# Layer 0 of a cross network as high and low float32r parts, with its products spread over a group

**Trace summary.** How to read it: one execution, slowest core, us unless ns; L and a number is a source line. 1 busy time by engine, 2 the same in 40 slices (tenths; PEclk the granted TensorE clock), 3 DMA queues, 4 the chain that set the end, 5 groups by cost and what they waited for, 6 DMA issues and landing times.

```text
span 671.8 us, 10383 instructions
## 1 busy us (share of the span) xinstructions
PE 652.2 (97%) x2906; PEld 499.1 (74%) x2906; DVE 512.8 (76%) x1330; ACT 460.8 (69%) x1604; POOL 461.5 (69%) x437
## 2 busy tenths in 40 slices
PE   4899999999999999999999999999999999999998
PEld 3576768677797777768688686867779777777877
DVE  4389888889836788888883689888984678888880
ACT  3275869687745777869583595968774577786971
POOL 6788797978754587878783469797865468644540
PEclk9899999999999999999999999999999999999999
DMA  7528824050310321414140040504032032130000
GB/s 188 138 66 236 228 45 138 9 137 11 102 45 3 100 48 48 99 23 124 20 127 7 20 122 8 140 8 137 12 96 52 2 99 49 48 98 0 1 0 1
DMA packets 45967, 47.64 MB, mean 71 GB/s; under 512 B 17686, under 2 KB 30213, under 8 KB 45782
## 3 DMA queue, kind: packets, MB, share of 16 engines
q1 hardware_dynamic: 39279, 43.15, 23.1%
q0 software_dynamic: 5664, 1.38, 2.6%
q10 hardware_dynamic: 967, 2.46, 1.3%
HBM read 40.40 MB, written 5.24 MB: 68 GB/s over the span
## 4 chain that ended last, share of the span: by engine, by line
PE 93%; DMA 3%; SPq 1%; ACT 1%; POOL 1%; DVE 1%; issue 1%; ACTq 0%
PE ring L625 21%; PE ring L626 21%; PE ring L627 21%; PE cur_ps L664 14%; PE aux L683 5%; PE aux L677 5%; PE aux L695 2%; PE aux L643 1%; PE aux L700 1%; DMA eg<-tables,idx 1%; POOL eg L327 1%; PE cur_ps L652 1%; SPq L257 1%; DMA x_by_field<-eg 1%; DMA z<-x_by_field 1%
## 5 line engine op out<-in xcount | busy, mean ns | idle before, releaser
L373 ACT ACTIVATE prod<-ring,xr 128x128 f32<-128x128 f32 x1472 | 413.7, 375 | 128.5 <-PE ring L627 119.1
L522 DVE SCALAR_TENSOR_TENSOR prod<-ring,xr,prod 128x128 f32<-128x128 f32 x1024 | 285.9, 343 | 108.6 <-PE ring L627 87.8
L625 PE MATMUL ring<-w1hi,chi 128*128 128x512 f32 (+1 forms) x640 | 304.5, 476 | 0.9 <-DVE clo L508 0.9
L626 PE MATMUL ring<-w1lo,chi 128*128 128x512 f32 (+1 forms) x640 | 249.6, 390 | 0.0
L627 PE MATMUL ring<-w1hi,clo 128*128 128x512 f32 (+1 forms) x640 | 249.6, 390 | 0.0
L327 POOL DMA_INDIRECT eg<-tables,idx x177 | 191.5, 1082 | 48.9 <-issue 48.1
L625 PEld LDWEIGHTS ring<-w1hi,chi 128*128 128x128 f32 x640 | 120.5, 188 | 49.6 <-issue 22.1
L626 PEld LDWEIGHTS ring<-w1lo,chi 128*128 128x128 f32 x640 | 121.0, 189 | 47.6 <-issue 21.6
L627 PEld LDWEIGHTS ring<-w1hi,clo 128*128 128x128 f32 x640 | 120.3, 188 | 25.9
L336 POOL TENSOR_TENSOR prod<-prod 128x512 f32<-128x512 f32 x64 | 94.5, 1477 | 51.6 <-DVE prod L522 51.5
L339 POOL TENSOR_TENSOR prod<-prod 128x512 f32<-128x512 f32 x64 | 88.2, 1379 | 43.0 <-DVE prod L522 39.2
(11 more groups left out here) (65 smaller groups left out, 238.1 us busy)
## 6 DMA issues: line engine op xcount, KB each, us to landing
z<-x_by_field SPq DMA_DIRECT2D x105, 240.0 KB, 5.2
a<-x_by_field SPq DMA_DIRECT2D x15, 240.0 KB
x_by_field<-eg SPq DMA_DIRECT2D x30, 110.0 KB
eg<-tables,idx POOLq DMA_INDIRECT x177, 2.6
w_sb<-w SPq DMA_DIRECT2D x1, 2496.0 KB, 9.9
xbd<-xr SPq DMA_DIRECT2D x128, 10.0 KB
s_sb<-w ACTq DMA_DIRECT2D x3, 640.0 KB, 10.5
x_by_field<-eg SPq DMA_DIRECT2D x15, 100.0 KB
```

The costliest lines, as they stand in the source:

```text
L373: ins = nc.scalar.activation(prod[:, t % 2, FQ * k + i, :], bank(t, q)[:, i * H:(i + 1) * H], ACT.Copy, scale=xr[:, g % 2, n, f:f + 1])
L522: ins = nc.vector.scalar_tensor_tensor(out=v, in0=bank(t, q)[:, i * H:(i + 1) * H], scalar=xr[:, g % 2, n, f:f + 1], in1=v, op0=ALU.mult, ...
L625: nc.tensor.matmul(o, chi[:, g % 2, c], w1hi[:, w], start=True, stop=False)
L626: nc.tensor.matmul(o, chi[:, g % 2, c], w1lo[:, w], start=False, stop=False)
```

**Timings so far.**

| what | before |
|---|---|
| median of three runs (lowest to highest) | 673.8 us (672.1 to 673.96) |
| the profiled execution: its time, its span | 673.57 us, 671.8 us |
| TensorE busy, share of the span | 652.2 us, 97% |
| VectorE busy | 512.8 us, 76% |
| ScalarE busy | 460.8 us, 69% |
| GpSimd busy | 461.5 us, 69% |
| share of TensorE in the chain that ended last | 93% |
| of it, the float32 matmuls of `contract0` (L664) | 14% |
| products of pairs (L501) on VectorE, 60 pieces | 77.7 us, mean 1296 ns |
| VectorE busy from 340 to 380 us, a stretch with the top layers | 22.32 of 40 us |
| VectorE waiting for ring banks that TensorE fills | 87.8 us |
| granted TensorE clock from 300 to 340 us, share of full speed | 1.00 |

**Computes.**

```python
x0 = xk = e                                   # (512, 39, 16)
for W in (f0, f1, f2):                        # (39*39, 128), (128*39, 128), (128*39, 128)
    z = jnp.einsum('bfd,bgd->bfgd', x0, xk).reshape(b, f * g, d)
    xk = jnp.einsum('bpd,pm->bmd', z, W)
    outs.append(xk)
z = jnp.sum(jnp.concatenate(outs, axis=1), axis=-1)      # (512, 384)
h = jnp.concatenate([z, dense_ctx], axis=1)
h = jnp.maximum(h @ W_top1 + b_top1, 0.0)
h = jnp.maximum(h @ W_top2 + b_top2, 0.0)
y = h @ W_top3
```

**Modification.**

- Layer 0 of groups 1 to 15 uses float32r: ScalarE copies the weights and each product z to `w0hi` and `zhi`, VectorE subtracts to get `w0lo` and `zlo`, and TensorE makes three matmuls for each block in place of one. Group 0 stays in float32.
- Products, copies, subtractions and the matmuls of layer 0 are placed at other quarters of the group.
- The gathers of group 3 and later are issued a group ahead, in other portions.
- z has one buffer in place of two; the load of z waits for the subtractions of the group before.
- The sums of layer 1 (`s_sb`) have five places of one group each in place of two of four groups; the weights of layer 0 lie in the fifth at first. The samples of every second turn come in another order, which the host puts back.

```diff
-Z_AFTER = (6, 7, 8, 9)
+Z_AFTER, ZLO_AFTER = (0, 1, 4, 6), (2, 5, 8, 9)
+ZHI_AFTER = (2, 4, 8, 12)
-L0_AT = (20, 22, 23, 25, 26, 28, 29)
-CHI_AFTER, CLO_AFTER, SUM_AFTER = 18, 12, 14
+L0_AT = (13, 20, 22, 27, 28, 30, 31)
+CHI_AFTER, CLO_AFTER, SUM_AFTER = 19, 13, 14
...
-Z_AFTER_0 = (9, 10, 11, 12)
+Z_AFTER_0, ZLO_AFTER_0 = (8, 9, 10, 11), (10, 11, 12, 13)
+ZHI_AFTER_0 = (15, 16, 17, 18)
-L0_AT_0 = (27, 29, 30, 32, 33, 35, 36)
-CHI_AFTER_0, CLO_AFTER_0, SUM_AFTER_0 = 21, 14, 15
+L0_AT_0 = (28, 30, 31, 33, 34, 36, 37)
+CHI_AFTER_0, CLO_AFTER_0, SUM_AFTER_0 = 22, 15, 15
...
-    if g == 0:
-        some = ((2, range(0, 4)), (2, range(4, 8)), (2, range(8, SLOTS)), (3, range(0, 3)))[n]
-    else:
-        some = ((g + 2, range(3, 6)), (g + 2, range(6, 9)), (g + 2, range(9, SLOTS)), (g + 3, range(0, 3)))[n]
-    return some
+    def before(t):
+        g, n = divmod(t, GT)
+        return min(g, 2) * 15 + max(g - 2, 0) * SLOTS + n * (4 if g < 2 else 3)
+    return [(2 + i // SLOTS, i % SLOTS) for i in range(before(t), before(t + 1)) if 2 + i // SLOTS < NG]
...
-        s_sb = sb("s_sb", [P, 2, F1, P])
+        s_sb = sb("s_sb", [P, TG + 1, F1, GB])
...
-        z = sb("z", [KP, 2, NJ, GC])
+        z = sb("z", [KP, NJ, GC])
+        zhi = sb("zhi", [KP, NJ, GC], F32R)
+        zlo = sb("zlo", [KP, NJ, GC], F32R)
+        w0hi = sb("w0hi", [KP, NJ * H], F32R)
+        w0lo = sb("w0lo", [KP, NJ * H], F32R)
...
-                if g >= 2:
-                    sp.wait_ge(l0_mm, piece(g - 2, len(pieces(g - 2)) - 1))
+                if g == 1:
+                    sp.wait_ge(l0_mm, piece(0, 1))
+                else:
+                    sp.wait_ge(zlo_done, (g - 1) * len(PAIRS))
                     sp.wait_ge(aux_mm, AUX["R" if g > 2 else "R half", g - 2] + 1)
...
+            def zhi_out(g, c):
+                lo, hi = PAIRS[c]
+                act.wait_ge(z_done, (g + 1) * len(PAIRS) + c + 1)
+                if g >= 2:
+                    act.wait_ge(l0_mm, piece(g - 1, 0))
+                nc.scalar.activation(zhi[:, lo:hi, :], z[:, lo:hi, :], ACT.Copy).then_inc(zhi_done, 1)
...
+            def zlo_out(g, c):
+                lo, hi = PAIRS[c]
+                dve.wait_ge(zhi_done, (g - 1) * len(PAIRS) + c + 1)
+                if g >= 2:
+                    dve.wait_ge(l0_mm, piece(g - 1, 0))
+                nc.vector.tensor_tensor(zlo[:, lo:hi, :], z[:, lo:hi, :], zhi[:, lo:hi, :].bitcast(F32),
+                                        ALU.subtract).then_inc(zlo_done, 1)
...
-                ins = nc.tensor.matmul(cur0_ps[:, :], w0_sb[:, j * H:(j + 1) * H], z[:, g % 2, j, :],
-                                       start=(j == 0), stop=(j == NJ - 1))
+                w = slice(j * H, (j + 1) * H)
+                pe.wait_ge(w0lo_done, 1)
+                pe.wait_ge(zlo_done, (g - 1) * len(PAIRS) + c + 1)
+                nc.tensor.matmul(cur0_ps[:, :], w0hi[:, w], zhi[:, j, :], start=(j == 0), stop=False)
+                nc.tensor.matmul(cur0_ps[:, :], w0lo[:, w], zhi[:, j, :], start=False, stop=False)
+                ins = nc.tensor.matmul(cur0_ps[:, :], w0hi[:, w], zlo[:, j, :], start=False, stop=(j == NJ - 1))
```

More of the change, by code:

```diff
@@ L79, in gathers @@
 def gathers(t):
-    g, n = divmod(t, GT)
-    if g == 0:
-        some = ((2, range(0, 4)), (2, range(4, 8)), (2, range(8, SLOTS)), (3, range(0, 3)))[n]
-    else:
-        some = ((g + 2, range(3, 6)), (g + 2, range(6, 9)), (g + 2, range(9, SLOTS)), (g + 3, range(0, 3)))[n]
-    return some
+    def before(t):
+        g, n = divmod(t, GT)
+        return min(g, 2) * 15 + max(g - 2, 0) * SLOTS + n * (4 if g < 2 else 3)
+    return [(2 + i // SLOTS, i % SLOTS) for i in range(before(t), before(t + 1)) if 2 + i // SLOTS < NG]
 def nth(g):
@@ L102, in piece, with place, batch_order @@
     return i + 1 if g == 0 else len(pieces(0)) + g
+def place(g):
+    turn, n = divmod(g, TG)
+    return turn * TG + (n if turn % 2 == 0 else (n - 1) % TG)
+def batch_order():
+    order = [0] * B
+    for g in range(NG):
+        order[place(g) * GB:(place(g) + 1) * GB] = range(g * GB, (g + 1) * GB)
+    return order
 def aux_order():
@@ L149, in build @@
         w0b_st = stage[0:KP, NJ * H:2 * NJ * H]
-        w0_sb = sb("w0_sb", [KP, NJ * H])
+        w0_sb = s_sb[0:KP, TG, :, :].rearrange("p f b -> p (f b)")[:, 0:NJ * H]
         ident = sb("ident", [KP, KP])
@@ L196, in build @@
         z_done = sem("z_done")
+        w0hi_done = sem("w0hi_done")
+        w0lo_done = sem("w0lo_done")
+        zhi_done = sem("zhi_done")
+        zlo_done = sem("zlo_done")
         l0_mm = sem("l0_mm")
@@ L223, in bank, with slot, of_turn @@
             return ring[:, (t * NQ + q) % NR, :]
-        def col(t):
-            return (t % (TG * GT)) * TB
+        def slot(g):
+            turn, n = divmod(g, TG)
+            return n if n or turn % 2 == 0 else TG
+        def of_turn(turn, f):
+            return s_sb[:, turn % 2:turn % 2 + TG, f, :]
         def x_first(g, lo, hi):
@@ L281, in _ @@
                         if h or j % 2 == 0:
-                            sp.dma_start(z[:, 0, j, lo:hi],
+                            sp.dma_start(z[:, j, lo:hi],
                                          x_dram[0, COPIES * j:COPIES * j + KP, lo:hi]).then_inc(half_b_in[h][c], 16)
@@ L298, in _ @@
                     for j in range(lo, hi):
-                        sp.dma_start(z[:, u, j, :], x_dram[g, COPIES * j:COPIES * j + KP, :]).then_inc(b_in[u][c], 16)
+                        sp.dma_start(z[:, j, :], x_dram[g, COPIES * j:COPIES * j + KP, :]).then_inc(b_in[u][c], 16)
                 samples_apart(g)
@@ L319, in gather @@
                 u = g % 2
[L320 to L324, removed]
-                for s in some:
+                for s in some:
+                    if s == 0 and g == 2:
+                        pool.wait_ge(half_out[0], COPIES * 16)
+                        pool.wait_ge(half_out[1], COPIES * 16)
+                    elif s == 0 and g > 2:
+                        pool.wait_ge(x_out, (g - 2) * COPIES * 16)
                     c = slots(g)[s]
@@ L361, in _ @@
                 early_sums(t)
-                if gathers(t)[0] < NG:
-                    gather(*gathers(t))
+                for g, s in gathers(t):
+                    gather(g, [s])
                 if t < NT - 1:
@@ L400, in s_out @@
                 act.wait_ge(aux_mm, AUX["S", t] + 1)
-                nc.scalar.activation(s_sb[:, t // (TG * GT) % 2, :, col(t):col(t) + TB],
+                g, n = divmod(t, GT)
+                nc.scalar.activation(s_sb[:, slot(g), :, n * TB:(n + 1) * TB],
                                      aux[:, 0:F1 * TB].rearrange("p (b f) -> p f b", b=TB), ACT.Copy).then_inc(aux_out, 1)
@@ L438, in _ @@
                     if j % 2:
-                        act.dma_start(z[:, 0, j, 0:HC], x_dram[0, COPIES * j:COPIES * j + KP, 0:HC]).then_inc(half_b_in[0][c], 16)
+                        act.dma_start(z[:, j, 0:HC], x_dram[0, COPIES * j:COPIES * j + KP, 0:HC]).then_inc(half_b_in[0][c], 16)
             r_half_out(0)
@@ L453, in _ @@
                         r_half_out(1)
+                    if g == 0 and at == 11:
+                        nc.scalar.activation(w0hi[:, :], w0_sb[:, :], ACT.Copy).then_inc(w0hi_done, 1)
                     if g == 0 and at == HALF_CHI_AFTER:
@@ L456, in _ @@
                     if g + 1 < NG:
+                        for c in range(len(PAIRS)):
+                            if at == (ZHI_AFTER if g else ZHI_AFTER_0)[c]:
+                                zhi_out(g + 1, c)
                         if at == (R_OUT_AFTER if g else R_OUT_AFTER_0):
@@ L491, in half_products @@
                 dve.wait_ge(half_b_in[h][c], (hi - lo) * 16)
-                nc.vector.tensor_tensor(z[:, 0, lo:hi, cols], z[:, 0, lo:hi, cols],
+                nc.vector.tensor_tensor(z[:, lo:hi, cols], z[:, lo:hi, cols],
                                         a3[:, 0, cols].rearrange("p (o c) -> p o c", o=1).broadcast_to([KP, hi - lo, HC]),
@@ L500, in pair_products @@
                 dve.wait_ge(b_in[u][c], nth(g) * (hi - lo) * 16)
-                nc.vector.tensor_tensor(z[:, u, lo:hi, :], z[:, u, lo:hi, :],
+                nc.vector.tensor_tensor(z[:, lo:hi, :], z[:, lo:hi, :],
                                         a3[:, u, :].rearrange("p (o c) -> p o c", o=1).broadcast_to([KP, hi - lo, GC]),
                                         ALU.mult).then_inc(z_done, 1)
+            def zlo_out(g, c):
[5 more added lines that the diff above has]
+                                        ALU.subtract).then_inc(zlo_done, 1)
             def clo_out(g, i=0):
@@ L512, in sum_cur0 @@
                 dve.wait_ge(l0_mm, piece(g, len(pieces(g)) - 1))
-                nc.vector.tensor_reduce(z0t[:, g * GB:(g + 1) * GB],
+                nc.vector.tensor_reduce(z0t[:, place(g) * GB:(place(g) + 1) * GB],
```

(25 more changed lines are left out.)

**Forecast.** The prediction took VectorE to replace TensorE as the limit in ordinary groups. It summed 673.8 + 5.5 (ordinary groups) - 3.3 (top-layer groups) + 1.5 (group 0) to about 677 us, 8 times in 10 within 662 to 688.

**Effect.** The edit cost 3.8% of the run time.

The changed kernel takes 698.52 us, median of four runs (697.16 to 699.98), against 673.34 us: a ratio of 1.0377 with a 95% interval of 1.035 to 1.0404. It is 3.8% slower. Its profiled execution took 697.16 us.

The account below looks back on a forecast made before the run.

Parts of the forecast that it names:

- TensorE's own saving, 0.15 us for each of 105 blocks, 16 us: Layer 0 on TensorE: three float32r matmuls take 0.70 us against 0.85, saving 1.1 us a group, 16 us in all.
- VectorE takes over as the limit, with 35.8 to 37.6 us of work a group: Ordinary groups: subtractions add 4.3 to 6.1 us to VectorE's 31.5 us, above the 35.0 us TensorE would need.
- A reading behind it: Subtraction pieces on VectorE: each takes 1.24 us, or 1.75 us, probably beside a sum on GpSimd.
- An ordinary group gets 0.5 us longer: Eleven ordinary groups: each ends about 0.5 us longer, 5.5 us in all.
- Group 0 costs 1 to 2 us: Group 0: products and subtractions crowd its second half, costing about 1 to 2 us, entered as 1.5 in the sum.
- Earlier gathers and the new buffers change little: Gathers issued earlier and the new buffers: should change little, with no term in the sum.
- The three groups with the top layers give back 1.1 us each: Three groups with the top layers: VectorE has room there, so each gives back 1.1 us, 3.3 us in all.
- The other side, 660 us if VectorE fits: Whole kernel: pieces meet GpSimd less often, VectorE fits into 35.0 us, about 660 us; chance of any faster result 0.38.

**Why the prediction was wrong.**

The main cause of the slowdown from 673.3 to 698.5 us is the work that the low part adds to VectorE: the subtractions of the product and its rounded copy. Without them, with all matmuls kept, the kernel took 671.2 us, about 27 us less; and subtractions of the same size added to a float32 layer 0 whose output they do not touch cost 19.2 us (681.9 to 701.1 us). In an ordinary group of 32 samples (one without the top layers) VectorE was busy 31.2 of 36.1 us before, and is busy 36.7 of 37.9 us after; TensorE, with 35.0 us of work, waits. Most of this waiting, 1.76 of 2.2 us in one group, is for GpSimd's sum of a tile, which is late too; but with the gathers moved behind these sums the wait went from 19.5 to 0.6 us in all, VectorE was still busy 41.25 of 41.95 us in a group, and the kernel took 741.9 us. VectorE, idle for 1.2 us of a group of the changed kernel, sets the length.

The steps of the prediction, one by one:

- *TensorE's own saving, 0.15 us for each of 105 blocks, 16 us.* Right for an ordinary group: with nothing in its way TensorE took 35.0 us, as worked out. Over the whole kernel it was 11.3 us (674.6 to 663.3 us), between two runs without the subtractions and with the products of the second group moved later, one with float32 layer 0, one with the three matmuls and ScalarE's copies.
- *VectorE takes over as the limit, with 35.8 to 37.6 us of work a group.* Right: measured 36.73 us busy. A reading behind it was off: the product that took 1.75 us before the change, put down to a sum on GpSimd as probable, started at 323.34 us, 0.42 us into a gather of 0.98 us; the next sum of GpSimd started only at 323.92 us.
- *An ordinary group gets 0.5 us longer.* This step failed. It set the length of the group to the middle of VectorE's busy time, though the prediction itself said "before any wait of its own". The group took 37.93 us, 1.2 us more than the busy time: 0.7 us of hand-overs, most of them between VectorE's own dependent sums, and a 0.52 us wait for ScalarE. The mean over ten ordinary groups was +1.3 us, 12.9 us in all; 5.5 us had been forecast for eleven, with the second group of the kernel among them, which lost 6.7 us by itself.
- *Group 0 costs 1 to 2 us.* This step failed as well. From the layer-0 sum of the first group (group 0) to that of the second it cost 6.0 us. Products and subtractions are packed into six of VectorE's sixteen places there, and TensorE's own layer 0 caught up with them: three waits for zlo of 2.08, 1.70 and 2.06 us. Without the subtractions this stretch took 22.60 us instead of 29.97.
- *Earlier gathers and the new buffers change little.* The buffers and the gathers (five of a group's eleven come earlier, from the third group on) cost little as far as the runs show: with them the kernel reached 663.3 us, 1.3% under the kernel before, once the subtractions were left out and the products of the second group moved back. No run takes the gathers or the buffers back alone. But the prediction did not look at what the earlier first product waits for. In the second group (group 1) it meets a load of z that has not landed: the kernel with float32 layer 0 and the rest of the change was 9.6 us slower than before (681.9 against 672.3 us), and with the products of that one group moved back it took 674.6 us, 7.3 us less.
- In the changed kernel itself group 1 lost 6.7 us in another way: there group 0 ran late, so the load had nearly landed (VectorE waited 0.16 and 0.30 us), and TensorE waited 3.65 us for a sum of GpSimd and then ran at half its clock until 102 us. Two gathers and one sum of GpSimd before that took 1.86 or 1.87 us each beside two products and a subtraction of VectorE, 2.9 us longer together than others of their kind. So the trace puts most of the wait on this meeting; no run of the changed kernel with those products and subtractions moved tests it.
- *The three groups with the top layers give back 1.1 us each.* They gave 0.3. Without the subtractions they gave 0.9 us (50.07 against 50.99 us). With them TensorE waits 0.40 us for ScalarE in each of the three; what makes ScalarE late there is not shown.
- *The other side, 660 us if VectorE fits.* This was a fair account of the gain: 663.3 us with the subtractions left out and the products of the second group moved back.

Together the stretches got 24.6 us longer where the forecast had 3.7 us (5.5 - 3.3 + 1.5). The mechanism, VectorE taking over as the limit, was right; the ordinary groups, the first group and the second were mis-sized, and the second for a wait that the prediction did not name.

A part of VectorE's 36.73 us is a meeting with GpSimd. The joining sum of 384 columns took 559 ns in the middle case and 1,543 ns at most, with a mean of 848 ns against 558 before. In the trace of the changed kernel, rows of VectorE and then of GpSimd:

```profile
163.16 1.21 DVE L542 TENSOR_TENSOR z<-z,a 120x1024 f32<-120x1024 f32 x1
...
177.62 1.54 DVE L585 TENSOR_TENSOR prod<-prod 128x384 f32<-128x384 f32 x1
```

```profile
163.31 2.21 POOL L364 TENSOR_TENSOR prod<-prod 128x512 f32<-128x512 f32 x1 [0.79 <-DVE prod L571]
...
176.99 1.75 POOL L367 TENSOR_TENSOR prod<-prod 128x512 f32<-128x512 f32 x1
```

In these two pairs the one that starts second ends late by about what is left of the first: GpSimd's sum, 1.29 us when alone, starts 0.15 us into VectorE's product and takes 2.21; VectorE's sum starts during GpSimd's and takes 1.54 in place of 0.56, ending 0.42 us behind it. The Trainium skill says this in SBUF — State Buffer, "Who interferes with whom": a VectorE instruction with two SBUF inputs contends with a GpSimd instruction that reads SBUF, and the one that comes second is blocked. By that rule a product from a PSUM bank and SBUF is not touched, and the trace agrees: each row of four fused products took 1.11 to 1.13 us throughout this group. Where the starts nearly coincide the order in the rows does not tell: GpSimd's sum of 256 columns at 172.28 us took 1.86 us in place of 0.76, though VectorE's subtraction started after it, at 172.35, and took its usual 1.21. How much of the ordinary group's 37.9 us this meeting makes was not isolated by a run. The last stretch, in which no gather is left, gives a hint:

```profile
607.97:644.13 36.16, 35.63 (x155) 27.95 (x154) 34.74 (x87) 30.34 (x104) 19.06 (x16) 1.00 0.04 10
```

VectorE is busy 34.74 us there, 2.0 us less than the 36.73 us of the group from 155.74 to 193.67 us, with the same work. Even so the group takes 36.16 us, above TensorE's 35.0.

**What to carry to other kernels.**

Splitting operands into high and low parts is paid for on the vector engines: before taking matmul time off TensorE, add the new elementwise work to the fullest other engine for one group, and take its hand-overs into the length of the group, not its busy time alone. An engine that is busy 36.7 of 37.9 us has no place to which pieces can be spread. When the last engine before a wait is late, look at what ran beside its work, not only at what it waited for. When a consumer moves earlier, look at the first group by itself: there the load has its shortest lead, and a single stall of a few microseconds (3.65 us here) can also cost the clock.

**What was not expected of the hardware.**

- A wait of TensorE of 3.65 us in the changed kernel, and another of 4.01 us in the one with float32 layer 0 and the rest of the change, went with a stretch at half clock: `contract_d` took 1.40 us in place of 0.70 right after the first, and the mean granted clock was 0.63 and 0.69 in two stretches of 5 us around the second. Waits of 2.08, 1.70 and 2.06 us in group 0 of the changed kernel did not; the clock was 1.00 from 46.6 to 76.6 us. Yet with the gathers moved behind the last sums, waits of 1.72 and 0.51 us close together were followed by a granted clock of 0.50 from 330.0 to 333.4 us. So the length of one wait does not tell it.
- GpSimd's issue of an indirect gather was longer beside VectorE's products too: 0.98 us when alone, and 1.87 us when it started at 170.38, 0.20 us into a product of 1.22 us.
- The order of gathers and sums on GpSimd, the same work in both cases, moved the kernel by 43 us (698.5 to 741.9).
